# A two-layer graph network on one core: node rows in pair order, another order of node work in layer two, packing masks in SBUF

## The edit

Partition `p` of a block of node rows held the four consecutive pairs `4p` to `4p + 3` of a group; now it holds pairs `p`, `128 + p`, `256 + p` and `384 + p`. Rows of `y_dram` and `out` are so moved in pieces of 512 bytes in place of 2,048, and the operands that were rearranged on VectorE and TensorE are read and written in order. In layer two, VectorE's norm moves from the odd to the even edge group, ahead of the sum; the squares move into the odd group; the one-hot of an edge group is built by one instruction in place of two; ScalarE does square root and squares ahead of the copy of the transposed rows. The packing masks lie in `nodes` (SBUF) in place of `pair` (PSUM).

```diff
--- before.py
+++ after.py
@@ -328,8 +328,16 @@
         n0, n1 = NodeSems("n0"), NodeSems("n1")
 
 
-        y_nodes = y_dram.rearrange("(k p j) c -> k p (j c)", p=P, j=D)
-        out_nodes = out.rearrange("(m r) c -> m (r c)", r=2).rearrange("(k p j) c -> k p (j c)", p=P, j=D)
+        out_pairs = out.rearrange("(m r) c -> m (r c)", r=2)
+
+        def node_rows(table, g):
+
+            return table[bass.ds(g * -DM + (K - 1) * DM, DM), :].rearrange("(j p) c -> p j c", p=P)
+
+        def by_row(t):
+
+            return t[:, :].rearrange("p (j c) -> p j c", j=D)
+
         y_rows = y_dram.rearrange("m (r c) -> (m r) c", r=2)
 
         turned = {}
@@ -387,13 +395,12 @@
                     node_load(q.group(-1), q.slot(-1), ns, lag)
                 if live(q.group(lag + 3)):
                     sp.wait_ge(ns.res, q.group(lag + 2))
-                    sp.dma_start(dst[bass.ds(q.group(lag + 3) * -1 + (K - 1), 1), :, :].rearrange("k p c -> (k p) c"),
-                                 res[q.slot(lag + 3)][:, :]).then_inc(ns.stored[q.slot(lag + 3)], 16)
+                    sp.dma_start(node_rows(dst, q.group(lag + 3)), by_row(res[q.slot(lag + 3)])
+                                 ).then_inc(ns.stored[q.slot(lag + 3)], 16)
 
             def node_load(g, i, ns, lag):
                 if lag:
-                    sp.dma_start(xt[i][:, :], y_nodes[bass.ds(g * -1 + (K - 1), 1), :, :].rearrange("k p c -> (k p) c")
-                                 ).then_inc(ns.loaded[i], 16)
+                    sp.dma_start(by_row(xt[i]), node_rows(y_dram, g)).then_inc(ns.loaded[i], 16)
                 else:
                     sp.dma_start(xt[i][:, :], x_pairs[:, bass.ds(g * -DM + (K - 1) * DM, DM)]
                                  ).then_inc(ns.loaded[i], 16)
@@ -403,10 +410,10 @@
                     sp.wait_ge(ns.stored[i], 16 * ((K + 1 - i) // 2))
 
             def nodes0(h, j):
-                node_step(Step(h, j), n0, y_nodes, 0)
+                node_step(Step(h, j), n0, y_dram, 0)
 
             def nodes1(h, j):
-                node_step(Step(h, j), n1, out_nodes, 1)
+                node_step(Step(h, j), n1, out_pairs, 1)
 
             def no_nodes(h, j):
                 pass
@@ -432,7 +439,7 @@
             with sp.Fori(NODES_FROM + NODES_HEAD, BODIES) as it:
                 body0(it, True, nodes0)
             for q in node_steps(Q_IN, 0):
-                node_step(q, n0, y_nodes, 0)
+                node_step(q, n0, y_dram, 0)
             all_stored(n0)
 
 
@@ -446,7 +453,7 @@
                 body1(it)
             body1(BODIES - 1)
             for q in node_steps(Q1_IN, 1):
-                node_step(q, n1, out_nodes, 1)
+                node_step(q, n1, out_pairs, 1)
             all_stored(n1)
 
 
@@ -666,8 +673,8 @@
 
 
             def nodes1(q):
+                node_root(q, n1, 1)
                 node_relu(q, n1, 1)
-                node_root(q, n1, 1)
 
             def stage1(g, u):
                 _, slots = nc.values_load_multi_w_load_instructions(
@@ -878,10 +885,7 @@
                         i = q.slot(0)
                         dve.wait_ge(ns.loaded[i], q.turns(0) * 16 + 16)
                         dve.wait_ge(ns.act, q.group(-1))
-                        dve.tensor_tensor(res_t[:, :].rearrange("q (j p) -> q j p", j=D),
-                                          xt[i][:, :].rearrange("q (p j) -> q j p", j=D),
-                                          act_t[:, :].rearrange("q (p j) -> q j p", j=D), ALU.add
-                                          ).then_inc(ns.sum, 1)
+                        dve.tensor_tensor(res_t[:, :], xt[i][:, :], act_t[:, :], ALU.add).then_inc(ns.sum, 1)
 
             def node_norm(q, ns, lag):
                 back = lag + 1
@@ -945,7 +949,7 @@
             def low_shift(i):
                 n = RW + HALO
                 by = 1 << i
-                mask = pair[0:ROWS, 0:n].bitcast(I32)
+                mask = nodes_i[0:ROWS, 3080:3080 + n]
                 settle()
                 chain(dve.tensor_scalar(mask, word, 1 << (16 + i), None, ALU.bitwise_and))
                 settle()
@@ -953,7 +957,7 @@
 
             def high_shift(i):
                 by = 1 << i
-                mask = pair[:, 0:T].bitcast(I32)
+                mask = nodes_i[:, 3080:3080 + T]
                 settle()
                 if i + LOW_BITS == 15:
                     chain(dve.tensor_scalar(mask, word_c[:, :], 31, None, ALU.logical_shift_right))
@@ -1121,12 +1125,10 @@
 
                 add1(0)
                 if build:
-                    build_hot1(g + 2, (u + 2) % U, 0, 2)
+                    build_hot1(g + 2, (u + 2) % U, 0, S)
                 add1(1)
-                if build:
-                    build_hot1(g + 2, (u + 2) % U, 2, S)
+                before()
                 add1(2)
-                before()
                 add1(3)
                 after()
 
@@ -1136,9 +1138,9 @@
                 if not nodes:
                     step1(g, u, build, True)
                 elif u % 2 == 0:
-                    step1(g, u, build, True, after=lambda: node_sum(q, n1, 1))
+                    step1(g, u, build, True, lambda: node_norm(q, n1, 1), lambda: node_sum(q, n1, 1))
                 else:
-                    step1(g, u, build, True, lambda: node_norm(q, n1, 1), lambda: node_squares(q, n1, 1))
+                    step1(g, u, build, True, lambda: node_squares(q, n1, 1))
 
             def body1(it, nodes=True, last=False):
                 for u in range(U):
@@ -1252,8 +1254,7 @@
 
                         pe.wait_ge(ns.sum, r)
                     pe.matmul(ps_uv[:, :], bdu[:, :], in_t[i][:, :], start=True, stop=False)
-                    pe.matmul(ps_uv[:, :].rearrange("q (j p) -> q j p", j=D), bdv[:, :],
-                              agg[:, bass.ds(r * -DM + (K - 1) * DM, DM)].rearrange("q (p j) -> q j p", j=D),
+                    pe.matmul(ps_uv[:, :], bdv[:, :], agg[:, bass.ds(r * -DM + (K - 1) * DM, DM)],
                               start=False, stop=True).then_inc(ns.uv, 1)
                 if lag and live(q.group(0)):
                     i = q.slot(0)
```

## The computation

```python
# x: (50000, 64) f32; 100000 edges (src, dst), sorted by dst, 50000 of them self loops
def layer0(x):                       # EdgeConv with batch norm
    xn = (x - mean) * rsqrt(var + eps) * gamma + beta
    feat = concatenate([xn[dst], xn[src] - xn[dst]], -1)
    msg = relu(feat @ W1 + b1) @ W2 + b2
    return relu(segment_max(msg, dst))
def layer1(x):
    agg = segment_sum(x[src], dst)
    return relu(x @ U.T + agg @ V.T)
x = layernorm(x + layer0(x))
x = layernorm(x + layer1(x))
```

## The kernel as it stood

| | value |
|---|---|
| median of three runs | 1704.6 us |
| profiled execution, its time | 1713.13 us |
| profiled execution, its span | 1711.2 us |
| PE, DVE, ACT, POOL busy | 1315.4, 1333.7, 797.3, 1171.5 us |
| gathers of layer one, L473 | 740, mean 1011 ns |
| gathers of layer two, L500 | 392, mean 968 ns |
| queue q1 (all loads and stores of rows) | 61568 packets, 92.43 MB, 16.3% of 16 engines' span |
| queue q0 (gathers) | 37632 packets, 38.61 MB, 11.5% |

### Its profile

The page is one execution under the profiler, slowest core; times in us unless marked ns, Lnnn a source line. Parts: engine busy times, 40 slices in busy tenths (PEclk is TensorE's granted clock), DMA queues, the critical chain, the costliest instruction groups (busy, mean ns, idle before and its releaser), DMA issues. The chain is left out here.

```text
span 1711.2 us, 43222 instructions
## 1 busy us (share of the span) xinstructions
PE 1315.4 (77%) x10640; PEld 809.6 (47%) x10640; DVE 1333.7 (78%) x3101; ACT 797.3 (47%) x2510; POOL 1171.5 (68%) x1191
## 2 busy tenths in 40 slices
PE   0698888888998999999888889734444478878786
PEld 0354445445545555555555555423333344444443
DVE  6789888898887899999888999745555566776775
ACT  4654345444454566666665566422222243343432
POOL 7747567777777777777777777167777777775510
PEclk9999899999999999999999999755555589999999
DMA  9322112222221233333333333211111123333321
GB/s 376 80 66 50 43 45 53 51 50 51 53 53 47 66 88 100 102 99 97 93 95 97 97 98 97 62 42 26 26 26 26 26 78 106 100 109 95 99 87 68
DMA packets 101315, 133.57 MB, mean 78 GB/s; under 512 B 29792, under 2 KB 55328, under 8 KB 100480
## 3 DMA queue, kind: packets, MB, share of 16 engines
q1 hardware_dynamic: 61568, 92.43, 16.3%
q0 software_dynamic: 37632, 38.61, 11.5%
q10 hardware_dynamic: 2048, 1.81, 0.4%
HBM read 106.64 MB, written 26.09 MB: 78 GB/s over the span
## 5 line engine op out<-in xcount | busy, mean ns | idle before, releaser
L473 POOL DMA_INDIRECT xx<-in_x,idx x740 | 747.9, 1011 | 269.5 <-issue 216.8
L500 POOL DMA_INDIRECT xx<-y_dram,src_packed x392 | 379.5, 968 | 184.7 <-issue 95.4
L739 DVE TENSOR_TENSOR agg<-agg,bank 128x65 f32 (+1 forms) x1568 | 338.5, 216 | 159.8 <-PE bank L1215 87.6
L798 DVE TENSOR_TENSOR_SCAN runmax<-masks,runmax,bank 64x512 f32<-64x512 bf16 x195 | 247.7, 1270 | 66.5 <-PE bank L1201 65.5
L771 DVE TENSOR_TENSOR_SCAN xsxd<-masks,xsxd,bank 64x512 f32<-64x512 bf16 x195 | 250.6, 1285 | 28.6 <-PE bank L1177 22.4
L548 ACT ACTIVATE xx<-xx,first 128x64 f32<-128x64 f32 x740 | 196.7, 338 | 122.4 <-DMA xx<-in_x,idx 122.3
L682 ACT COPY xsxd<-xx 128x64 f32 x784 | 133.9, 241 | 256.8 <-POOLq L506 169.8
L1184 PE MATMUL bank<-ident,runmax 64*128 64x64 f32 x1568 | 220.4, 282 | 36.0 <-DVE runmax L798 35.4
L1194 PE MATMUL bank<-xsxd,wh 128*128 128x512 f32 x392 | 232.3, 676 | 0.5 <-DVE cols L858 0.4
L1184 PEld LDWEIGHTS bank<-ident,runmax 64*128 64x128 f32 x1568 | 193.0, 191 | 77.5 <-DVE runmax L798 65.2
L1201 PE MATMUL bank<-hid,w 128*64 128x512 f32 x392 | 218.2, 639 | 0.6 <-ACT mrow L566 0.6
(11 more groups left out here) (148 smaller groups left out, 1367.2 us busy)
## 6 DMA issues: line engine op xcount, KB each, us to landing
masks<-mask_dram SPq DMA_DIRECT2D x392, 64.0 KB, 2.5
nodes<-in_x_pairs SPq DMA_DIRECT2D x49, 256.0 KB
y_dram<-nodes SPq DMA_DIRECT2D x49, 256.0 KB, 2.0
nodes<-y_dram SPq DMA_DIRECT2D x49, 256.0 KB
out<-nodes SPq DMA_DIRECT2D x49, 256.0 KB, 2.1
xx<-in_x,idx POOLq DMA_INDIRECT x740
agg<-in_x_pairs SPq DMA_DIRECT2D x5, 2048.0 KB, 23.9
xx<-y_dram,src_packed POOLq DMA_INDIRECT x392
```

Source lines behind the costliest of these rows:

```text
L473: pool.indirect_dma_start(out=rows0(g, g % U)[:, s, 0:C], out_offset=None, in_=x, in_offset=bass.IndirectOffsetOnAxis(ap=idx[:, col:col + ...
L500: pool.indirect_dma_start(out=xx_all[:, at:at + C], out_offset=None, in_=y_rows, in_offset=bass.IndirectOffsetOnAxis(ap=idx1[:, 4 * g + s: ...
L739: dve.tensor_tensor(w, w, ps[:, s, :], ALU.add).then_inc(added, 1)
L798: dve.tensor_tensor_scan(runmax[i][0:C, :], masks[uc][0:C, :], ps_m[0:C, :], start, ALU.add, ALU.max).then_inc(s_ms, 1)
```

## Expected

The prediction took a 6.70 us TensorE-VectorE cycle to bound layer two's steps, then GpSimd's gathers at 5.2 us. It summed 1704.6 - 72 - 10 - 4 = 1619 us, range 1592 to 1655.

## Timing with the edit

Faster: a run takes 4.3% less time than it did.

The kernel after took 1629.2 us (median of four executions, 1628.2 to 1633.6) against 1704.4 us: a ratio of 0.957, 95% interval 0.954 to 0.959. The profiled execution took 1633.6 us with a span of 1631.6 us; that of before was 8.7 us above its own median, that of after 4.4 us, so the spans differ by 79.6 us and the medians by 75.3.

The account below looks back on a forecast made before the run.

Parts of the forecast that it names:

- The product: Layer two's bdv product, two strided passes in 1.97 us per step: without the stride it should give back 0.8 to 0.9 us.
- the norm ahead of the sum: Layer two's node steps: normalisation moved before the sum takes 2.1 us out of the TensorE-VectorE cycle; GpSimd then bounds at 5.2 us.
- Layer one: First layer, VectorE 90% busy: residual addition from 1.07 to about 0.7 us, 18 us over 49, perhaps 10 let through.
- The masks: Packing masks held in SBUF: predicted to give 2 us.
- The way to slower: 512-byte rows quadruple packets of 147 transfers; at twice 72 ns each, the kernel ends near 1860 us; slower: 0.04.
- the tail: The kernel's tail: predicted to give 2 us.

## Looking back

### Why the prediction came out near the time although its parts did not

**The outcome.** The change saved 75 us of 1704 (ratio 0.957), and 1619 us were predicted for the 1629 measured. The main cause is the pair order of the node rows, which let two instructions read memory in order. With layer two's programs as before, so that only the pair order and the masks in SBUF were left, the kernel took 1618.6 us, less than the 1629.2 us of the whole change. In the traces of before and after, layer two's node work shrank by 42 us and layer one's by 39; the start gained 12 through the masks; and the stretch of layer two ahead of its node work lost 13. That the total came out within 10 us is luck: layer two gave some 45 us less than expected and the rest some 39 us more.

**The product.** It was expected that the product of `agg` with `bdv`, freed of its stride, gives back 0.8 to 0.9 us a step in the second layer. That is what happened: the two passes went from 2 times 1.08 to 2 times 0.593 us, and with all else of layer two as before the step went from 6.70 to 5.75 us and the node work from 326.8 to 281.3 us. The stride was in the reading alone; the prediction also spoke of a strided write, but the output was written in order before too. The Trainium skill ("SBUF — State Buffer", section "Door 1: The DMA port swizzle") states that SBUF has lines of 16 bytes and that an access pays when it crosses to a new one. The old step of four floats did so at each element, and the trace agrees, with 1.08 against 0.593 us. The same section gives four fp32 as how far one can stride for free; here the step of four was not free, and the measurement decides.

**The step that failed: the norm ahead of the sum.** It was to take 2.1 us out of the cycle in which TensorE and VectorE wait for each other, leave VectorE with 4.8 us a step, and make GpSimd the bound at 5.2 us; that was 72 us with the product. Measured were 5.85 us a step and 42 us. The 2.1 us did leave the cycle, but VectorE then became the bound: its own program takes 5.85 us a step, not 4.8.

Of the 5.85 us, 5.07 are work, 0.27 more than was put down (the old step had 6.70 less a wait of 1.67 to 1.78, so 4.92 to 5.03 already). The other 0.78 us are pauses while its queue loads the window starts of the next edge group into registers (0.34 us, and what stands around it). Before, such a load ran under the squares (0.68 us; in the trace of before both start at 1504.99 us). In the new order two short additions stand there, and the loads are bare: the gap from the last addition of the odd group to the first of the even one is 0.53 us, and at the loop's turn 1.02 us. The estimate took VectorE's time outside its wait as work that stays the same in any order.

With the one-hot in two instructions the old order needs 5.75 us a step (1618.6 us in all), the new one 5.88 (1622.0 us): the new order is worth nothing. With the one-hot in one instruction it is worth 10 us (1629.2 against 1639.2), as the long instruction then stands in the old cycle.

**A cost that was not foreseen: the one-hot in one instruction.** In layer two, up to its first node step, GpSimd's gathers are the bound: they follow each other at 0.30 us. The instruction of 512 columns (0.69 us) delays a gather that starts while it runs, by 0.3 to 0.5 us, and 47 of the first 200 gathers were so delayed. The distance of gathers rises from 1.28 to 1.34 us. With the instruction split alone the kernel took 1622.0 us, and this stretch 272.8 us instead of 283.9.

**Layer one.** It was expected that VectorE bounds it and that 10 of the 18 us by which 49 residual additions get shorter come through. The additions got 20 us shorter and gave 30: with that addition strided again the kernel took 1663.3 us, and layer one's node work 504.7 us in place of 474.8. GpSimd was the bound, with 0.30 us between gathers before and after. The strided addition (1.07 us, both inputs in SBUF) stretched a gather from 0.94 to between 1.6 and 2.6 us, 29 times in 320 us and so in nearly every step; read in order it takes 0.66 us and stretches one by 0.1 in every second step. VectorE's busy share of 90% was read as the bound, while the gathers, at 1.37 us where 1.25 are possible, carried the stalls.

The stalls account for the stretch: 41.7 us of them before, 33.5 with the strided addition put back, 3.1 after, for 513.7, 504.7 and 474.8 us of node work.

The Trainium skill ("SBUF — State Buffer", section "Who interferes with whom") states that a VectorE instruction with two inputs in SBUF contends with GpSimd instructions that read SBUF. The trace agrees for these gathers, which read their row numbers from SBUF: all 29 long ones overlap the addition, while 91 one-hots of 0.69 us in layer one of after, with one input in PSUM, stretched a gather by 0.01 us at most. The same section says of `tensor_tensor` that it was not seen to stall a DMA. Here the measurement differs, as those 29 gathers are DMAs that GpSimd issues.

**The masks.** Put at 2 us, they were worth more: with the masks alone back in PSUM, the node work began 10 us later (598.6 us, against 588.1) and the kernel took 1646.6 us, 17 more. A mask written to SBUF takes 0.66 to 0.83 us in place of 1.20 and 0.58 in place of 0.95, 6.4 us for sixteen. The rest fits TensorE's clock. Ahead of the node work TensorE spent 44.4 us at 1.2 GHz with the masks in PSUM, and 20.5 to 34.1 us in six traces with the masks in SBUF, in which that stretch grew by some 0.42 us for each such us. From this the clock's share is estimated at 4 us against the trace of after; no run changed the clock alone.

**The way to slower.** Four times the packets for 147 transfers were feared at 72 ns each. They added 5 ns of engine time for each added packet, and held nothing up that a run shows; no run took the small pieces back alone.

**The sum.** The forecast was 72 us for layer two, 10 for layer one, 2 for the masks and 2 for the tail. By the traces, layer two's node work gave 32 us less than expected (42 for 74, the tail with it) and the stretch ahead of it took 13 more; layer one gave 29 more and the masks 10 more. That leaves 6 of the 10 us between 1619 and 1629; the other 4 are the difference between the two profiled executions and the medians.

### What to carry to other kernels

An operand in SBUF that stepped by four floats cost twice here: 1.6 to 1.8 times its own time, and, on VectorE, a stall of GpSimd's gathers beside it; look for gathers longer than the usual 0.94 us and at what runs above them. A busy share of 90% does not make an engine the bound: GpSimd was it, at 78%, because its pauses were all of the same 0.30 us. Before an instruction is moved out of a cycle between engines, add up the moving engine's program in its new order, with its register loads: here they were hidden behind an instruction of 0.68 us and bare behind two of 0.2. Two short instructions can be better than one long one where another engine's gathers are the bound.

### What the runs showed of the hardware

- A gather that started while a one-hot on VectorE ran (both inputs in SBUF) was held up: it ended 0.81 or 0.82 us after it in all 52 cases beside one-hots of 0.69 us and all 44 beside one-hots of 0.42 us. So the delay was at most 0.5 and 0.25 us, and it depends on where the instruction falls.
- A strided addition (1.05 to 1.09 us, step of four floats) also held up a gather that it began 0.7 us into, and so by up to 1.7 us; 25 of 29 such gathers ended 0.82 or 0.83 us after the addition, the other four shortly before its end.
- A one-hot of 0.69 us that began 0.22 us or more into a gather cost nothing, and a residual addition in order (0.66 us) that began 0.3 us into one cost 0.1. At the same place, 0.19 us ahead of a gather's start, the addition cost 0.35 us and one-hots 0.37 or 0.38, so they differ by where they fall more than by kind.
- Cutting rows from 2,048 to 512 bytes added 5 ns of DMA engine time for each added packet. The median time from issue to landing of all transfers on nodes is 3.0 us after, 2.3 before.
